# Degree sums moved from the first dispatch into the chunk loop of the first experts

## The edit

The degrees leave the dispatch block. `experts` gets them as an argument: every body s from 0 to 105 ends, on VectorE and on TensorE, with a slot of `DEG_STEP` = 8 columns. 832 columns are padded to `DEG_COLS` = 106 x 8 = 848, the padding being zero. The making of the constants stands ahead of VectorE's loop, and the root, its reciprocal, the transpose and the store of the result stand after the loops. The working tiles are half as wide.

```diff
+DEG_STEP = -(-COLS // CHUNKS0)
+DEG_COLS = CHUNKS0 * DEG_STEP
...
-    def beside(self, block):
...
+    def vector_slot(self, dve, g, u):
+
+        nc, pairs_of = self.c.nc, BUCKETS // TWICE
+        if not (static(g) and g < 2):
+            dve.wait_ge(self.multiplied, g - 1)
+        j = bass.ds(g * DEG_STEP, DEG_STEP)
+        nc.vector.tensor_tensor(self.tile[:, u]...,  ALU.is_equal).then_inc(self.made, 1)
+        nc.vector.tensor_tensor(self.node[:, u], self.node_of[:], self.src_node[:, j].unsqueeze(1).broadcast_to([P, P, DEG_STEP]), ALU.is_equal)
+        dve.wait_ge(self.made, g + 2)
+        many = [P, DEG_STEP, 3, pairs_of, TWICE]
+        nc.vector.tensor_tensor(self.weighted[:, u]..., ALU.mult).then_inc(self.weighted_done, 1)
+
+    def tensor_slot(self, pe, g, u):
+
+        nc = self.c.nc
+        pe.wait_ge(self.weighted_done, g + 1)
+        for j in range(DEG_STEP):
+            last = nc.tensor.matmul(self.pd[:, 0:3 * BUCKETS], self.node[:, u, :, j], self.weighted[:, u, j].rearrange("p f t -> p (f t)"),
+                                    start=static(g) and g == 0 and j == 0, stop=False, skip_group_check=True)
+        last.then_inc(self.multiplied, 1)
...
@@ experts, tensor, end of body(s, u)
                         last = nc.tensor.matmul(po[v][:, 0:D], h_t[:, v, m],
...
                     last.then_inc(down, 1)
+                if degrees is not None and runs(s):
+                    degrees.tensor_slot(pe, s, u)
             stages(pe, body)
+            if degrees is not None:
+                degrees.tensor_finish(pe)
...
@@ experts, vector, end of body(s, u)
                     nc.vector.tensor_tensor(y[:, v], po[v][:, 0:D], b2[:, bass.ds(e, 1)].rearrange("p o n -> p (o n)"),
                                             ALU.add).then_inc(out_done, 1)
+                if degrees is not None and runs(s):
+                    degrees.vector_slot(dve, s, u)
+            if degrees is not None:
+                degrees.vector_start(dve)
             stages(dve, body)
+            if degrees is not None:
+                degrees.vector_finish(dve)
...
@@ program
-            with ExitStack() as ctx_d:
-                degrees = Degrees(c, ctx_d, deg, dinv, dinv_row, ident, iota)
...
-                dispatch(c, "d0", rows["xn1"], place0, TOP0, xs[0], beside=while_dispatching)
+            degrees = Degrees(c, ctx_f, deg, dinv, dinv_row, ident, iota)
+            dispatch(c, "d0", rows["xn1"], place0, TOP0, xs[0], beside=fetch.finish)
             experts(c, "x0", xs[0], ys[0], CHUNKS0, expert, ident, HID0, w1, None, w2, b2,
-                    beside=lambda b: scatter.part(b, "x0", SORTS))
+                    beside=lambda b: scatter.part(b, "x0", SORTS), degrees=degrees)
```

More of the change, by code:

```diff
@@ L51 @@
 TWICE = 2
-DEG_TILE, DEG_NODE, DEG_WEIGHT, DEG_LEN = 0, 2 * COLS, 3 * COLS, 9 * COLS
 PIECES = 6
@@ L74 @@
 CHUNKS1 = -(-((NODES_PAD * TOP1 + EXPERTS * (P - 1)) // P) // 2) * 2
+DEG_STEP = -(-COLS // CHUNKS0)
+DEG_COLS = CHUNKS0 * DEG_STEP
+DEG_TILE, DEG_NODE, DEG_WEIGHT, DEG_LEN = 0, 2 * DEG_COLS, 3 * DEG_COLS, 9 * DEG_COLS
 REC0 = 2
@@ L984, in _ @@
             deg, pieces = self.deg, self.pieces
-            nc.scalar.activation(deg[:, DEG_TILE:DEG_NODE].rearrange("p (c i) -> p c i", i=TWICE),
+            act.wait_ge(set_up, 1)
+            nc.scalar.activation(deg[:, DEG_TILE:DEG_TILE + 2 * COLS].rearrange("p (c i) -> p c i", i=TWICE),
                                  self.tiles[1].unsqueeze(2).broadcast_to([P, COLS, TWICE]), ACT.Copy)
-            nc.scalar.activation(deg[:, DEG_NODE:DEG_WEIGHT], pieces[:, :, SRC_NODE], ACT.Copy)
-            nc.scalar.activation(deg[:, DEG_WEIGHT:].rearrange("p (c f i) -> p c f i", f=3, i=TWICE),
+            nc.scalar.activation(deg[:, DEG_NODE:DEG_NODE + COLS], pieces[:, :, SRC_NODE], ACT.Copy)
+            nc.scalar.activation(deg[:, DEG_WEIGHT:DEG_WEIGHT + 6 * COLS].rearrange("p (c f i) -> p c f i", f=3, i=TWICE),
                                  pieces[:, :, WEIGHT:WEIGHT + 3].unsqueeze(3).broadcast_to([P, COLS, 3, TWICE]), ACT.Copy).then_inc(doubled, 1)
@@ L997, in _ @@
             nc.vector.memset(self.one[:], 1.0)
+            for first, n in ((DEG_TILE, 2), (DEG_NODE, 1), (DEG_WEIGHT, 6)):
+                nc.vector.memset(self.deg[:, first + n * COLS:first + n * DEG_COLS], 0.0)
             nc.vector.memset(hit, 0.0).then_inc(set_up, 1)
@@ L1838, in __init__ @@
         self.tile_of = c.sb(ctx, "dg_tile_of", [P, BUCKETS], BF16)
[L1839 to L1842, removed]
+        self.node_of = c.sb(ctx, "dg_node_of", [P, P, DEG_STEP], BF16)
+        self.node = c.sb(ctx, "dg_node", [P, 2, P, DEG_STEP], BF16)
+        self.tile = c.sb(ctx, "dg_tile", [P, 2, DEG_STEP, BUCKETS], BF16)
+        self.weighted = c.sb(ctx, "dg_weighted", [P, 2, DEG_STEP, 3, BUCKETS], BF16)
         self.deg = c.sb(ctx, "dg_deg", [P, 4, TILES], FP32)
@@ L1849, in __init__ @@
         self.pt = c.ps(ctx, "dg_pt", [P, 512])
-    def beside(self, block):
-        nc = self.c.nc
[L1854 to L1925, removed]
@@ new lines, in start @@
+    def start(self):
+        c = self.c
+        self.made = c.sem("dg_made")
+        self.weighted_done = c.sem("dg_weighted")
+        self.multiplied = c.sem("dg_multiplied")
+        self.small = c.sem("dg_small")
+        self.root = c.sem("dg_root")
+        self.stored = c.sem("dg_stored")
+        self.src_tile = self.inputs[:, DEG_TILE:DEG_NODE].rearrange("p (c i) -> p c i", i=TWICE)
+        self.src_node = self.inputs[:, DEG_NODE:DEG_WEIGHT]
+        self.weights = self.inputs[:, DEG_WEIGHT:].rearrange("p (c f i) -> p c f i", f=3, i=TWICE)
@@ new lines, in vector_start @@
+    def vector_start(self, dve):
+        nc = self.c.nc
+        nc.vector.tensor_copy(self.node_of[:], self.iota[:, 0:P].unsqueeze(2).broadcast_to([P, P, DEG_STEP]))
+        nc.vector.tensor_copy(self.tile_of[:], self.iota[:, 0:BUCKETS]).then_inc(self.made, 1)
+        dve.wait_ge(self.made, 1)
+    def vector_slot(self, dve, g, u):
[3 more added lines that the diff above has]
+        j = bass.ds(g * DEG_STEP, DEG_STEP)
+        nc.vector.tensor_tensor(self.tile[:, u].rearrange("p c (t i) -> p c t i", i=TWICE),
+                                self.tile_of[:].rearrange("p (t i) -> p t i", i=TWICE).unsqueeze(1).broadcast_to([P, DEG_STEP, pairs_of, TWICE]),
+                                self.src_tile[:, j].unsqueeze(2).broadcast_to([P, DEG_STEP, pairs_of, TWICE]), ALU.is_equal).then_inc(self.made, 1)
+        nc.vector.tensor_tensor(self.node[:, u], self.node_of[:], self.src_node[:, j].unsqueeze(1).broadcast_to([P, P, DEG_STEP]), ALU.is_equal)
+        dve.wait_ge(self.made, g + 2)
+        many = [P, DEG_STEP, 3, pairs_of, TWICE]
+        nc.vector.tensor_tensor(self.weighted[:, u].rearrange("p c f (t i) -> p c f t i", i=TWICE),
+                                self.tile[:, u].rearrange("p c (t i) -> p c t i", i=TWICE).unsqueeze(2).broadcast_to(many),
+                                self.weights[:, j].unsqueeze(3).broadcast_to(many), ALU.mult).then_inc(self.weighted_done, 1)
@@ new lines, in tensor_slot, with vector_finish, then @@
+    def tensor_slot(self, pe, g, u):
[5 more added lines that the diff above has]
+        last.then_inc(self.multiplied, 1)
+    def vector_finish(self, dve):
+        nc, N, small = self.c.nc, DEG_COLS // DEG_STEP, self.small
+        n = [0]
+        def then(ins):
+            n[0] += 1
+            ins.then_inc(small, 1)
+            dve.wait_ge(small, n[0])
+        dve.wait_ge(self.multiplied, N)
+        then(nc.vector.tensor_scalar(self.deg[:, 0], self.pd[:, 0:TILES], 1.0, None, ALU.add))
+        then(nc.vector.tensor_tensor(self.deg[:, 1], self.deg[:, 0], self.pd[:, BUCKETS:BUCKETS + TILES], ALU.add))
+        then(nc.vector.tensor_tensor(self.deg[:, 2], self.deg[:, 1], self.pd[:, 2 * BUCKETS:2 * BUCKETS + TILES], ALU.add))
+        nc.vector.tensor_scalar(self.pos[:], self.deg[:, 2], 0.0, None, ALU.is_gt)
+        then(nc.vector.tensor_scalar(self.deg[:, 3], self.deg[:, 2], 1e-30, None, ALU.max))
+        dve.wait_ge(self.root, 1)
+        then(nc.vector.reciprocal(self.inv[:], self.sd[:]))
+        then(nc.vector.tensor_tensor(self.dinv[:], self.inv[:], self.pos[:], ALU.mult))
+        dve.wait_ge(self.multiplied, N + 1)
+        then(nc.vector.tensor_copy(self.by_tile[:], self.pt[0:TILES, 0:P]))
@@ new lines, in scalar_finish, with tensor_finish @@
+    def scalar_finish(self, act):
+        act.wait_ge(self.small, 4)
+        self.c.nc.scalar.activation(self.sd[:], self.deg[:, 3], ACT.Sqrt).then_inc(self.root, 1)
+        act.wait_ge(self.small, 7)
+        act.dma_start(self.dinv_row.rearrange("(t p) -> t p", p=P), self.by_tile[:]).then_inc(self.stored, 16)
+        act.wait_ge(self.stored, 16)
+    def tensor_finish(self, pe):
+        pe.wait_ge(self.small, 6)
+        self.c.nc.tensor.transpose(self.pt[0:TILES, 0:P], self.dinv[:], self.ident[:]).then_inc(self.multiplied, 1)
@@ L2083, in experts @@
 @phase
```

(16 more changed lines are left out.)

## The computation

```python
deg = jax.ops.segment_sum(ew_sl, row_sl, num_segments=N)
dinv = jnp.where(deg > 0, jax.lax.rsqrt(deg), 0.0)
norm = dinv[row_sl] * ew_sl * dinv[col_sl]
```

```python
gate_scores = x @ Wg + bg
_, idx = jax.lax.top_k(gate_scores, K)          # K = 2
h = gelu(einsum('td,edh->teh', xf, W1) + b1)    # D = 256, H = 512
y = einsum('teh,ehd->ted', h, W2) + b2
```

## Where the time went without the edit

| what | value |
|---|---|
| median of 3 runs | 4699.97 us (4699.61 to 4708.43) |
| the profiled execution's own time | 4699.98 us |
| its span in the profile | 4698.3 us |
| mean granted TensorE clock | 0.819 |
| busy PE, PEld | 3307.9 us (70%), 2533.4 us (54%) |
| busy DVE, ACT, POOL | 2316.4 us (49%), 851.7 us (18%), 2417.2 us (51%) |
| first start in the first dispatch on GpSimd | 1710.26 us |
| first issue of the first experts (load of x) | 2002.92 us |
| last bias add of the first experts | 2403.42 us |

### Profiler output for the unedited kernel

The page is one execution under the profiler, slowest core; times in us unless marked ns, Lnnn a source line. Parts: engine busy times, 40 slices in busy tenths (PEclk is TensorE's granted clock), DMA queues, the critical chain, the costliest instruction groups (busy, mean ns, idle before and its releaser), DMA issues. The chain is left out here.

```text
span 4698.3 us, 76300 instructions
## 1 busy us (share of the span) xinstructions
PE 3307.9 (70%) x18703; PEld 2533.4 (54%) x18704; DVE 2316.4 (49%) x5257; ACT 851.7 (18%) x2471; POOL 2417.2 (51%) x2251
## 2 busy tenths in 40 slices
PE   5487887878879846099940666666666899739991
PEld 4254554545545735089940344444444689729991
DVE  7677878788873778033334344444444431301112
ACT  0122332333222300023310000000000134313330
POOL 0277777777765669730035777777777200040005
PEclk9688988989999755599975777777777799869995
DMA  2766655544442740322246333333333421331115
GB/s 91 225 162 171 164 146 157 134 130 130 131 109 70 193 134 12 136 68 70 71 139 206 105 105 106 106 106 105 106 106 106 98 81 48 107 122 36 37 35 169
DMA packets 527622, 532.72 MB, mean 113 GB/s; under 512 B 205017, under 2 KB 450442, under 8 KB 526666
## 3 DMA queue, kind: packets, MB, share of 16 engines
q0 software_dynamic: 102880, 262.88, 19.6%
q1 hardware_dynamic: 253856, 138.95, 10.9%
q10 hardware_dynamic: 170698, 128.74, 8.9%
HBM read 406.36 MB, written 123.92 MB: 113 GB/s over the span
## 5 line engine op out<-in xcount | busy, mean ns | idle before, releaser
L1584 POOL DMA_INDIRECT e_rows<-xn,e_rec x832 | 916.8, 1102 | 439.6 <-issue 234.9
L1665 PE MATMUL e_pa<-e_rows,e_pick 128*128 x1928 | 716.5, 528 | 571.1 <-DVE e_pick L1609 552.1
L1584 POOL DMA_INDIRECT e_rows<-y,e_rec x868 | 822.1, 947 | 311.0 <-issue 228.1
L1665 PEld LDWEIGHTS e_pa<-e_rows,e_pick 128*128 128x128 f32 x1928 | 463.2, 260 | 824.1 <-issue 751.7
L1665 PE MATMUL e_pa<-e_msg,e_pick 128*128 128x256 f32 x1856 | 579.9, 439 | 210.5 <-DVE e_msg L1605 208.9
L1665 PEld LDWEIGHTS e_pa<-e_msg,e_pick 128*128 128x128 f32 x1856 | 345.0, 207 | 420.0 <-DVE e_msg L1605 251.2
L1609 DVE TENSOR_SCALAR e_pick<-node_ids,e_rec 128x128 f32 x964 | 294.7, 376 | 481.1 <-SPq L1540 242.8
L2174 PE MATMUL x_po<-w,x_ht 128*128 x1744 | 402.9, 379 | 0.0
L252 POOL COPY m_at<-place 128x14 int32 (+3 forms) x14 | 2.8, 203 | 767.8 <-POOLq L131 767.8
L1357 ACT ACTIVATE so_pick_lo<-iota,so_minus_lo 128x128 bf16<-128x128 f32 x832 | 249.8, 388 | 616.7 <-PE so_py L1372 434.1
L1654 PE MATMUL e_pe<-w_edge,e_attr 64*128 64x256 f32 x1856 | 353.9, 461 | 2.1 <-DVE so_moved L908 2.1
(11 more groups left out here) (289 smaller groups left out, 4757.3 us busy)
## 6 DMA issues: line engine op xcount, KB each, us to landing
e_attr<-in_attr_pairs ACTq DMA_DIRECT2D x464, 64.0 KB
x_x<-xs SPq DMA_DIRECT2D x162, 128.0 KB
ys<-x_y ACTq DMA_DIRECT2D x162, 128.0 KB
e_rows<-y,e_rec POOLq DMA_INDIRECT x868, 2.7
xs<-zeros ACTq DMA_DIRECT2D x32, 424.0 KB
so_ids<-ids_src ACTq DMA_DIRECT2D x64, 208.0 KB
e_rows<-xn,e_rec POOLq DMA_INDIRECT x832
g_x<-x SPq DMA_DIRECT2D x98, 128.0 KB, 2.1
```

The source lines that it names most:

```text
L1584: pool.indirect_dma_start(out=rows[:, u, k], out_offset=None, in_=table, in_offset=bass.IndirectOffsetOnAxis(ap=rb[:, u, k, row_word:row_w ...
L1665: last = nc.tensor.matmul(pa[u % 2][:, 0:D], pick[:, u % 2, k], moving, start=k == 0, stop=k == PAIR - 1)
```

## Forecast, written ahead of the run

The experts' stage, bound by TensorE before, would be set by a chain of waits between VectorE and TensorE: +389 us there, about +8 for closing and constants, -143 in the dispatch, +254 in all, about 4950 us, range 4850 to 5080.

## Timing with the edit

Slower: a run takes 5.4% more time than it did.

The change made the kernel slower: 4963.22 us median of 3 runs (4934.51 to 4968.58) against 4699.97 us, a ratio of 1.0541 with a 95% interval of 1.049 to 1.0593. The two other executions took 29 and 34 us longer than it, and no trace shows in which stage. Its mean granted clock was 0.835, that of the two others 0.832 and 0.833.

The account below looks back on a forecast made before the run.

Parts of the forecast that it names:

- The dispatch gives 143 us back: First dispatch: without degrees, GpSimd's first issue takes 0.96 us instead of 144.25 us, so 143 us come off the end.
- The experts' stage gets a serial chain: Experts' stage: VectorE's columns follow its bias add after TensorE's down product, and TensorE waits for them, 2.5 us per chunk.
- The period at full clock: Experts' stage, per chunk: 3.73 us as before, 2.5 us wait and 0.6 us for eight matmuls, 6.8 us.
- The clock: Experts' stage: granted clock about 0.87 with TensorE busy for 63%, making the period 7.4 us.
- The small terms: Closing of the degrees, now at the experts' stage's end, and the constants' copy: about +8 us.
- The strongest way to faster: Experts' stage: VectorE's columns get ahead of the down product, a chunk costs 0.6 us more: 4629 us; faster given 0.05.

## Looking back

### Why the prediction was right

Forecast was 4950 us (4850 to 5080); measured were 4963.22 us.

**The dispatch gives 143 us back: right.** The forecast read one GpSimd issue of 144.25 us, which lasted as long as VectorE made degree operands in bfloat16, as a hold by that work. With the degrees gone the first issue took 0.98 us and the dispatch 143.8 us less. With the degrees left in the dispatch, but one float32 operand in each of VectorE's operations, no issue of the dispatch took more than 3.09 us; yet most took 2.26 to 2.80 us, and the kernel took 4721.32 us in its one run. So the single long hold came with the bfloat16 operations, but float32 ones keep GpSimd waiting too.

**The experts' stage gets a serial chain: right, and this is the main cause.** The forecast said that VectorE makes a chunk's columns only after its bias add, which waits for TensorE's down product of the same body, while TensorE waits for the columns before it may go on. The trace has this wait at 2.36 us in a chunk, 247 us of idle TensorE in all, and the stage took 374 us more. The two runs that break the chain at either end show it: with TensorE's slot one body later and nothing else changed the kernel took 4615.63 us, with VectorE's columns at the head of the body 4620.23 us, about 345 us less than the changed kernel and 1.8% and 1.7% less than the kernel before. With seven of the eight added matmuls left out and the waits kept it still took 4906.84 us.

**The period at full clock: right, its parts a little off both ways.** It was put at 6.8 us, a wait of 2.5 us and 4.3 us of work on TensorE. Two bodies at full clock took 6.86 and 7.06 us, with 2.36 us of waiting and 4.50 and 4.70 us of work. The eight matmuls took 0.70 us and not 0.6 (2300.60 to 2301.30), and VectorE's eight columns 1.66 us and not 1.5 (2298.89 to 2300.55); but of the 0.3 us put down for registers and semaphores hardly anything was there, as TensorE began 0.05 us after the last column. That the period fits better than its parts is partly luck.

**The clock: a term that was off.** The forecast took a granted clock of about 0.87, being guided by a later stretch with 66% of TensorE busy and a clock of 0.76. Measured was 0.94 with 68% busy. The busy share of another stage was thus a poor measure of the clock of this one. The mean distance between two bias adds came to 7.24 us ((2634.96 - 1874.26) / 105) instead of 7.4, and the stage to +374 us instead of +389. TensorE's busy time for a chunk nevertheless came out as forecast, 4.9 us (522.48 / 106, against 4.3 / 0.87): there was more work at full clock and less loss by the clock, and the two errors cancelled. What is left is the wait, smaller by 0.15 us in each of 106 chunks, about the 15 us.

**The small terms and the total.** The closing of the degrees and the constants' copies, put at 8 us together, took 3.4 us behind the last bias add and 0.8 us ahead of the first chunk. The stages of the profiled execution add up to +234 us, against +254 forecast, while the medians differ by +263. That the forecast of 4950 us lies within 13 us of the median is therefore in part chance.

**The strongest way to faster** was that the columns get ahead of the down product, for 4629 us. In the changed kernel they don't, as its order of instructions says: TensorE's wait for them is the cause above. Where the order was changed so that they do, the kernel took 4615.63 and 4620.23 us: the price given for that case was right within 14 us.

### What to carry to other kernels

Work put into a pipelined loop to fill idle engines costs little if the throughput of each engine allows it and also the consumer never needs in a body what the producer makes behind a wait for that same consumer. Compare the positions of both halves in program order, and put one body between them, or put the producer's half ahead of its wait: here the same work cost 374 us in one position and 58 us in the other. And where one engine's instruction lasts far longer than its like (144.25 us here, against 0.96 us), look at what another engine does without a gap beside it; moving that work away was worth 144 us in the dispatch.

The busy share of another stage is no measure of a stage's clock: the guess of 0.87 taken from it stood against 0.94 measured. Such a term is better carried as a range.

### What the runs showed of the hardware

An indirect DMA issue of GpSimd, 0.96 us when alone, lasted 144.25 us while VectorE ran bfloat16 operations with two inputs in SBUF back to back, and ended 0.85 us after the last of them (1721.21 + 144.25 = 1865.46, the last ended at 1864.61). In the experts' stage of the changed kernel, where three such operations come at a time with other work and idle time of VectorE between the groups, GpSimd's indirect issues took 0.95 to 1.69 us. Windows of the kernel before over the hold, 146 instructions of VectorE busy for 143.30 of 144.10 us:

```profile
1721.30:1865.40 144.10, 108.93 (x787) 95.08 (x786) 143.30 (x146) 0.00 (x0) 144.10 (x1) 0.50 0.00 0
```

The timeline of VectorE in the kernel before, around the end of the hold:

```profile
1862.07 1.22 DVE L1879 TENSOR_TENSOR dg_node<-dg_node_of,deg 128x2048 bf16<-128x2048 bf16 x1
1863.21 1.40 DVE L1882 TENSOR_TENSOR dg_weighted<-dg_tile,deg 128x2400 bf16<-128x2400 bf16 x1
1866.92 0.21 DVE L1895 TENSOR_SCALAR dg_deg<-dg_pd 128x49 f32<-128x49 f32 x1 [2.31 <-PE dg_pd L1919]
```

The Trainium skill, page "SBUF — State Buffer", section "Who interferes with whom", says that a VectorE instruction with two SBUF inputs contends with a GpSimd instruction that reads SBUF. These traces agree, with 144.25 us for one issue, which reads its row numbers (`d_at`) from SBUF. By the same section the shared ports are an exclusive lock, which whoever issues first holds for the whole instruction. With a float32 operand in each operation the traces fit a lock of one instruction (2.26 and 2.80 us an issue, each ending 0.9 us after the next boundary). With all operands bfloat16 the one issue was held through some 146 `tensor_tensor` instructions, far longer than one. The section also infers that `tensor_tensor` doesn't stall the making of descriptors. Here an indirect issue was stalled by it; whether it stood in its reading of the row numbers or in the making of descriptors, these runs don't show.

The granted clock also was not a function of the busy share: 0.94 at 68% busy in the changed experts' stage, 0.76 at 66% in the second graph layer's edges. In the experts' stage the idle time came as one gap of 2.4 us in each chunk; what in the two stages makes the difference wasn't tried.
